# Attention rounds skewed by one, the residual added from PSUM, weight conversions spread over other stages, and the query-key product put ahead of the values

**Profiler page.** One profiled execution on the slowest core, in us unless ns is written; L12 is line 12 of the kernel. 1 busy time (PEld: TensorE's weight loads), 2 busy tenths in 40 slices (PEclk: granted clock), 3 DMA queues, 4 the chain that ended last, 5 costly groups with the idle time before them and its releaser, 6 DMA issues.

```text
span 2734.9 us, 41115 instructions; the slowest of 8 cores (2686.9 to 2734.9 us)
## 1 busy us (share of the span) xinstructions
PE 2209.2 (81%) x14908; PEld 1439.6 (53%) x14908; DVE 1022.8 (37%) x1899; ACT 807.2 (30%) x1116; POOL 691.1 (25%) x665
## 2 busy tenths in 40 slices
PE   4699977668999859884999999999999996445884
PEld 2244434445444435651767676777677775224562
DVE  3440444554234324467122222222222224545565
ACT  2123323331222313310333333333333331222332
POOL 1000001110001100001334343444344432544544
PEclk9899987999999879885999999999999998777997
DMA  9831779995057996101566565556655665777766
GB/s 179 127 41 16 78 123 170 168 169 79 1 56 91 184 159 151 54 32 35 164 195 201 193 183 173 177 185 205 197 178 186 179 138 201 240 250 232 261 233 214
DMA packets 170981, 417.05 MB, mean 152 GB/s; under 512 B 39936, under 2 KB 72720, under 8 KB 164640
## 3 DMA queue, kind: packets, MB, share of 16 engines
q0 software_dynamic: 113264, 221.91, 41.0%
q1 hardware_dynamic: 57520, 192.51, 20.1%
HBM read 546.38 MB, written 179.31 MB: 265 GB/s over the span
## 4 chain that ended last, share of the span: by engine, by line
PE 63%; DMA 15%; DVE 11%; issue 6%; POOL 3%; ACT 1%; DVEq 0%; SPq 0%; POOLq 0%; ACTq 0%
PE PS L773 20%; PE PS L795 12%; PE PS L639 8%; DMA RA<-wb,XNB 7%; PE PS L653 6%; PE PS L605 5%; PE PS L622 4%; DMA x1d<-RG 4%; PE PS L746 2%; PE PS L672 2%; DVE RG L1305 2%; POOL RV L540 2%; DVE lnb L1033 1%; PE PS L663 1%; DVE lnb L1034 1%
## 5 line engine op out<-in xcount | busy, mean ns | idle before, releaser
L773 PE MATMUL PS<-XS,RA 128*128 128x256 bf16 x5056 | 583.4, 274 | 26.7 <-DMA RA<-wb,XNB 24.8
L773 PEld LDWEIGHTS PS<-XS,RA 128*128 128x128 bf16 x5056 | 489.9, 98 | 87.7 <-issue 30.6
L495 POOL DMA_INDIRECT RA<-wb,XNB x237 | 235.1, 992 | 524.9 <-PE PS L773 247.6
L965 ACT COPY XS<-PS 128x1024 bf16<-128x1024 bf16 x190 | 192.1, 1011 | 537.5 <-PE PS L746 495.9
L795 PE MATMUL PS<-RA 128*128 128x512 bf16 x1264 | 285.6, 379 | 17.6 <-DMA RA<-wb,XNB 16.9
L1278 DVE COPY RA<-PS 128x512 f32<-128x512 f32 x158 | 109.3, 692 | 490.5 <-PE PS L795 476.4
L1270 DVE TENSOR_TENSOR RA<-RA,PS 128x512 bf16<-128x512 f32 x222 | 151.2, 687 | 336.1 <-PE PS L773 301.6
L795 PE MATMUL PS<-RM,RA 128*128 128x512 bf16 x512 | 134.9, 426 | 162.6 <-DVE RG L1297 113.6
L653 PE MATMUL PS<-RV,RA 128*128 128x512 bf16 x1024 | 249.1, 406 | 12.9 <-DVE RV L1084 12.9
L773 PE MATMUL PS<-XS,RX 128*128 128x256 bf16 x2048 | 234.6, 276 | 0.8 <-issue 0.8
L639 PE MATMUL PS<-RX,RG 128*128 128x512 bf16 x1024 | 221.3, 379 | 2.1 <-ACT RG L884 2.1
(11 more groups left out here) (180 smaller groups left out, 2287.3 us busy)
## 6 DMA issues: line engine op xcount, KB each, us to landing
yd<-RA SPq DMA_DIRECT2D x158, 512.0 KB
wb<-w POOLq DMA_DIRECT2D x48, 1024.0 KB, 16.8
RG<-x SPq DMA_DIRECT2D x32, 512.0 KB, 11.4
x1d<-RG SPq DMA_DIRECT2D x32, 512.0 KB, 6.5
RG<-x1d SPq DMA_DIRECT2D x32, 512.0 KB, 5.4
out<-RG SPq DMA_DIRECT2D x32, 512.0 KB, 4.6
RA<-x SPq DMA_DIRECT2D x16, 512.0 KB, 10.2
XS<-x SPq DMA_DIRECT2D x16, 512.0 KB, 7.7
```

The lines of the kernel that those rows point to most:

```text
L495: g.indirect_dma_start(out=dst, out_offset=None, in_=src, in_offset=bass.IndirectOffsetOnAxis(ap=col(widx, i), axis=0), bounds_check=last_ ...
L773: ins = t.matmul(bank((0 if first else 2) + j)[:, (gp % 2) * 256:(gp % 2 + 1) * 256], W[:, c0:c0 + P], XT[n % 2][:, a * 256:(a + 1) * 256] ...
L965: s.copy(blocks(XT[n % 2], DS)[:, :, q * P:(q + 1) * P], blocks(bankb(7), DS)).then_inc(s_xT, 1)
```

**Timings so far.**

| quantity | value |
|---|---|
| time, 3 runs | 2726.94, 2730.33 and 2803.43 us, median 2730.33 us |
| the profiled execution, slowest core (6): its own time, which is its span | 2734.9 us |
| spans of the 8 cores | 2686.9 to 2734.9 us |
| busy: PE, DVE, ACT, POOL | 81%, 37%, 30%, 25% |
| chain that ended last | PE 63%, DMA 15%, DVE 11%, issue 6%, POOL 3% |
| values of batch 0 begin, M begins, projection 0 begins | 41.88, 166.67, 195.25 us |
| attention of batch 0 | 368.97 to 643.2 us; rounds begin at 489.67, 506.70, 523.75 us in the chain |
| attention of batch 1 | 879.95 to 1114.14 us; late rounds begin at 1064.89, 1074.37, 1083.86 us in the chain |
| experts | 1114.14 us to the end |

**Reference program.**

```python
def layer(x):                      # x: [16, 2048, 1024] float32; ln = LayerNorm without weights
    h = ln(x)
    q, k, v = h @ Wq.T + bq, h @ Wk.T + bk, h @ Wv.T + bv
    w = softmax(q @ k.T / sqrt(1024), axis=-1)
    x = x + ln(einsum("bqk,bqd->bkd", w, v))        # summed over the queries
    t = ln(x).reshape(-1, 1024)
    score = softmax(t @ gate_w.T)                    # 16 experts: the best 2 of 4 groups, then the best 4 experts
    y = sum over the 4 experts e of a token: score_e * ((silu(t @ w1[e]) * (t @ w3[e])) @ w2[e])
    z = (silu(t @ ws1) * (t @ ws3)) @ ws2            # the shared expert, 1024 wide; an expert is 512 wide
    return x + ln(y + z)
```

**Modification.**

- Rounds: TensorE transposes the tile of batch 1 one round later (rows_T(TT + kb - 1) in round kb). VectorE takes statistics of the next tile after normalizing this one, and the inverse root for the second normalization at the head of the next round. The tiles of x keep two buffers.
- Residual: ScalarE no longer writes the first normalized result. VectorE computes x + attended * rstd from PSUM in one instruction; the subtracted mean * rstd, one number per row, is kept in `nma` and taken off in the last normalization's bias. Two `tb` buffers instead of three, one `xfT` instead of two, and rings of four for the residual rows and their stores instead of two.
- Conversions: 3 in the values of batch 0, 6 in each projection, 11 in each score stage, 6 in the attention of batch 0, 5 in the values of batch 1; before, 8 in the values of batch 0, 8 in each score stage, 16 in the attention of batch 0, 8 in the attention of batch 1.
- Order: Wq and Wk are loaded ahead of Wv and M is computed ahead of the transposes of Wv and of the values. VectorE evicts the values eight tiles behind the normalization and does the 16 key shares after them.
- The first attention round waits for the scaled values one tile at a time.

```diff
--- before.py
+++ after.py
...
@@ -191,9 +192,9 @@
         junk = XS[:].bitcast(BF16)[:, 1024:2048]
-        xr = [RG[:, i * 1024:(i + 1) * 1024] for i in range(2)]
-        tb = [RG[:, 2048 + i * 1024:2048 + (i + 1) * 1024] for i in range(3)]
-        xfT = [RG[:, 5120 + i * 1024:5120 + (i + 1) * 1024] for i in range(2)]
+        xr = [RG[:, i * 1024:(i + 1) * 1024] for i in range(4)]
+        tb = [RG[:, 4096 + i * 1024:4096 + (i + 1) * 1024] for i in range(2)]
+        xfT = RG[:, 6144:7168]
         xn2b = [RGb[:, 14336 + i * 1024:14336 + (i + 1) * 1024] for i in range(2)]
...
@@ -338,27 +339,34 @@
+            q.wait_ge(v_r, TT)
+            for gti in (TT, TT + 1):
+                q.dma_start(out=xs(gti), in_=rows(x_in, gti)).then_inc(d_x1[gti % 2], 16)
+
+            def load_residual(i):
+                q.dma_start(out=xr[i % 4], in_=rows(x_in, i)).then_inc(d_xr[i % 4], 16)
+
+            def store_xn2(i):
+                q.wait_ge(g_xb, i + 1)
+                q.dma_start(out=rows(xn2d, i), in_=xn2b[i % 2]).then_inc(d_xns[i % 2], 16)
+
             for b in range(NB):
                 q.wait_ge(t_sc, (b + 1) * TT)
-                for kb in range(2):
-                    q.dma_start(out=xr[kb], in_=rows(x_in, b * TT + kb)).then_inc(d_xr[kb], 16)
-                if b == 0:
-                    q.wait_ge(v_r, TT)
-                    for gti in (TT, TT + 1):
-                        q.dma_start(out=xs(gti), in_=rows(x_in, gti)).then_inc(d_x1[gti % 2], 16)
+                for kb in range(4):
+                    load_residual(b * TT + kb)
                 for kb in range(TT):
                     i = b * TT + kb
                     q.wait_ge(v_x1, i + 1)
-                    q.dma_start(out=rows(x1d, i), in_=xr[kb % 2]).then_inc(d_x1s[kb % 2], 16)
+                    q.dma_start(out=rows(x1d, i), in_=xr[i % 4]).then_inc(d_x1s[i % 4], 16)
                     if b == 0 and kb + 2 < TT:
                         q.wait_ge(v_r, TT + kb + 1)
                         q.dma_start(out=xs(TT + kb + 2), in_=rows(x_in, TT + kb + 2)).then_inc(d_x1[kb % 2], 16)
-                    q.wait_ge(g_xb, i + 1)
-                    q.dma_start(out=rows(xn2d, i), in_=xn2b[kb % 2]).then_inc(d_xns[kb % 2], 16)
-                    if kb + 2 < TT:
-                        q.wait_ge(s_xn2, i + 1)
-                        q.wait_ge(d_x1s[kb % 2], 16 * (i // 2 + 1))
-                        q.dma_start(out=xr[kb % 2], in_=rows(x_in, i + 2)).then_inc(d_xr[kb % 2], 16)
+                    if kb >= 1:
+                        store_xn2(i - 1)
+                        if kb + 3 < TT:
+                            q.wait_ge(s_xn2, i)
+                            q.wait_ge(d_x1s[(i - 1) % 4], 16 * ((i - 1) // 4 + 1))
+                            load_residual(i + 3)
                     if b == 1 and kb == 3:
                         q.wait_ge(t_V, NT)
...
@@ -427,9 +436,10 @@
             last_w, last_x, last_y = g.to_reg(NEXP * P - 1), g.to_reg(NTOK - 1), g.to_reg(RT * 256 - 1)
-            for h in range(2):
-                g.dma_start(out=blocks(Wv_b, DS)[:, 4 * h:4 * h + 4, :],
-                            in_=Wv[512 * h:512 * h + 512, :].rearrange("(a p) d -> p a d", p=P)).then_inc(d_wv, 16)
+            for W, dst, landed in ((Wq, Wq_b, d_wq), (Wk, Wk_b, d_wk), (Wv, Wv_b, d_wv)):
+                for h in range(2):
+                    g.dma_start(out=blocks(dst, DS)[:, 4 * h:4 * h + 4, :],
+                                in_=W[512 * h:512 * h + 512, :].rearrange("(a p) d -> p a d", p=P)).then_inc(landed, 16)
             g.memset(identb[:], 0.0)
             g.memset(identf[:], 0.0)
...
@@ -455,16 +460,23 @@
-            k = 0
-            for j in range(8):
-                g.wait_ge(t_V, 2 * j + 1)
-                convert(k)
-                k += 1
+            turns = iter(range(3 * NEXP))
+
+            def convert_next(ready, value):
+
+                g.wait_ge(ready, value)
+                convert(next(turns))
+
+            for j in (10, 13, 16):
+                convert_next(t_V, j)
             for b in range(NB):
-                for j in range(8):
-                    g.wait_ge(t_sc, b * TT + 2 * j + 1)
-                    convert(k)
-                    k += 1
+                if b == 1:
+                    for j in (1, 4, 7, 10, 13):
+                        convert_next(t_V, TT + j)
+                for j in (1, 6, 11, 16, 21, 26):
+                    convert_next(t_G, b * NCH * DS + j)
+                for j in (1, 2, 4, 5, 7, 8, 10, 11, 13, 14, 15):
+                    convert_next(t_sc, b * TT + j)
                 if b == 1:
                     g.wait_ge(v_n1, NT)
...
@@ -485,10 +497,10 @@
                         g.wait_ge(d_xns[kb % 2], 16 * (i // 2))
-                    g.tensor_copy(xn2b[kb % 2], tb[kb % 3]).then_inc(g_xb, 1)
-                    if k < 3 * NEXP:
-                        convert(k)
-                        k += 1
+                    g.tensor_copy(xn2b[kb % 2], tb[kb % 2]).then_inc(g_xb, 1)
+                    if b == 0 and kb in (1, 4, 7, 10, 13, 15):
+                        convert(next(turns))
+            assert next(turns, None) is None
             def load_w(dst, src, i, landed):
...
@@ -644,11 +645,12 @@
                 if kb == 0:
-                    t.wait_ge(v_vs, (b + 1) * TT)
-                    t.wait_ge(s_exp, (b + 1) * TT)
+                    t.wait_ge(s_exp, (b + 1) * TT - 1)
                 if kb >= 2:
-                    t.wait_ge(s_t, i - 1)
+                    t.wait_ge(v_x1, i - 1)
                 for qc in range(TT):
+                    if kb == 0:
+                        t.wait_ge(v_vs, b * TT + qc + 1)
                     for dh in range(2):
                         ins = t.matmul(bank(2 * (kb % 2) + dh), Ab[:, qc * S + kb * P:qc * S + (kb + 1) * P],
...
@@ -677,20 +679,16 @@
                     attend(b, kb)
-                    if b == 0:
-                        rows_T(TT + kb)
+                    if b == 0 and kb >= 1:
+                        rows_T(TT + kb - 1)
                     if kb >= 2:
                         gate_T(i - 2)
...
                         gate_mm(i - 3)
-
-
-            rows_T(0)
-            rows_T(1)
-            for gti in range(TT):
-                if gti + 2 < TT:
-                    rows_T(gti + 2)
-                values(gti)
+                if b == 0:
+                    rows_T(NT - 1)
+
+
             t.wait_ge(d_wq, 32)
             t.wait_ge(v_bq, 1)
...
@@ -717,6 +709,29 @@
                     ins.then_inc(t_M, 1)
+            t.wait_ge(d_wv, 32)
+            for dt in range(DS):
+                if dt == 0:
+                    t.wait_ge(s_setup, 1)
+                if dt >= 2:
+                    t.wait_ge(s_wvT, dt - 1)
+                for a in range(DS):
+                    ins = t.transpose(bankb(6 + dt % 2)[:, a * P:(a + 1) * P],
+                                      Wv_b[:, a * D + dt * P:a * D + (dt + 1) * P], identb[:])
+                ins.then_inc(t_wvT, 1)
+
+            rows_T(0)
+            rows_T(1)
+            for gti in range(TT):
+                if gti + 2 < TT:
+                    rows_T(gti + 2)
+                values(gti)
+            t.wait_ge(s_xnT, TT)
+            for j in range(DS):
+                for a in range(DS):
+                    ins = t.matmul(bank(6)[:, 3 * j:3 * j + 3], Wk_b[:, a * D + j * P:a * D + (j + 1) * P],
+                                   bq3[:, 3 * a:3 * a + 3], start=(a == 0), stop=(a == DS - 1))
+            ins.then_inc(t_b, 1)
             project(0)
             scores(0)
...
@@ -895,56 +909,64 @@
                 s.wait_ge(t_gt, i + 1)
-                if i >= 2:
-                    s.wait_ge(t_gm, i - 1)
-                s.copy(xfT[i % 2][:, 0:512], bank(4))
-                s.copy(xfT[i % 2][:, 512:1024], bank(5)).then_inc(s_xfT, 1)
+                if i >= 1:
+                    s.wait_ge(t_gm, i)
+                s.copy(xfT[:, 0:512], bank(4))
+                s.copy(xfT[:, 512:1024], bank(5)).then_inc(s_xfT, 1)
             def take_logits(i):
...
-            def normalize(b, kb):
-                i = b * TT + kb
-                sd(2 + kb % 2, (v_sta, i + 1), s_sda)
+            def normalize(i):
+                sd(4 + i % 2, (v_stb, i + 1), s_sdb)
+                s.wait_ge(v_mb, i + 1)
+                if i >= 2:
+                    s.wait_ge(t_gt, i - 1)
+                    s.wait_ge(g_xb, i - 1)
+                s.activation(tb[i % 2], xr[i % 4], AF.Identity, bias=mrstd(4 + i % 2),
+                             scale=rstd(4 + i % 2)).then_inc(s_xn2, 1)
+
+            def attended(b):
                 if b == 0:
-                    sd(kb % 2, (v_st1, TT + kb + 1), s_sd1)
-                s.wait_ge(v_ma, i + 1)
-                if i >= 3:
-                    s.wait_ge(t_gt, i - 2)
-                    s.wait_ge(g_xb, i - 2)
-                s.activation(tb[kb % 3], bank(2 * (kb % 2), 2), AF.Identity, bias=mrstd(2 + kb % 2),
```

(143 more changed lines are left out.)

**Effect.** Faster: a run takes 6.3% less time than it did.

The changed kernel takes 2561.88 us (median; the kernel before 2730.33 us), a ratio of 0.9372 with a 95% interval of 0.9331 to 0.9413. That is 168 us less, where 145 us less was forecast. The medians here are over all executions of a kernel; the ratios leave out the slow ones, in which the cores of one die took longer at a lower granted clock.

The account below looks back on a forecast made before the run. Three stretches ahead of the experts were held below TensorE's pace by waits, transfers and conversions. Gains of 66 + 59 + 12 + 8 = 145 us from 2730 us gave 2585 us, range 2540 to 2640 us.

Parts of the forecast that it names:

- the earlier start: Start of both attentions: they begin earlier, a gain of 8 us in all.
- the experts: Stage from 1,114 us on: keeps its 1,621 us.
- the skew: Attention of batch 0: transposing the next batch's tile one round later removes TensorE's wait, 87.6 us in 16 waits.
- the x load: Attention of batch 0: 7.5 us load plus 5.5 us VectorE work make 13 us rounds, 208 us, 66 us less.
- those 23 us: Attention of batch 1: start and weights, added to 16 rounds of 9.5 us; 175 us remain of 234, 59 less.
- the ring: Attention of batch 1: residual buffers double to four while eight conversions leave; no size of its own within the 59 us.
- Before the first projection: Start of kernel: weight product moves into PE's transfer waits, 19.2 us of key shares stand bare; net gain 12 us.
- The way to the other side: Attentions: 17 conversions of 10 us overrun, x loop takes 16 us; 25 us gain remains, 2705 us; within 2% had 0.06.

**Why the forecast held, and which term was mis-sized.**

The forecast was 2585 us, and the kernel takes 2562. The total is nearer than its terms: the gain was 21 us larger than forecast in the attention of batch 0, 6 in that of batch 1, 3 ahead of the scores and 4 in the earlier start, and the experts, which were to keep their time, took 11 us more and hid part of that.

The main cause of the 168 us is in the two attentions: 87 us in batch 0 and 65 us in batch 1, out of medians of 271 and 224 us. In batch 0 the cause is a closed chain that was cut, with a transfer that then had to be short; in batch 1 it is residual rows that no longer stand behind weight conversions.

**Batch 0, the mechanism was right.** The forecast said that TensorE's wait for the next batch's normalized tile, 87.6 us in 16 waits, would go with the skew. It went to 6.8 us. With the skew alone undone, TensorE waited 54.9 us in 16 waits and the 16 rounds took 227 us instead of 185: the skew is worth 42 us. The forecast gave the skew all of the wait, and that was too much: 87.6 us had become 54.9 us without it. 43 of the 87 us lie between the old rounds with few conversions (270 us) and the new rounds without the skew (227 us). In one round of each, the wait was 2.1 us shorter, since VectorE no longer takes the next tile's statistics inside it, and TensorE's transposes and gate 1.5 us shorter, at a granted clock of 1.00 instead of 0.65. Which of the other edits to the round brings this was not tried alone.

Before the change a round was attention product, wait, transposes and gate in sequence, 17.0 us, and with only the conversions taken out of the old rounds it remained 17.0 us, although the x load then landed in 4.3 us instead of 7.5. The DMA share was then 0.47 instead of 0.89: the transfers did not bound that stage, the chain of waits did.

**Batch 0, the size was wrong: the x load.** The forecast put the new round at 13 us, a loop of a 7.5 us load and 5.5 us of VectorE work, so 208 us in all; the rounds took 185 us, a round 11.7 us. The loop was the right one. With the key share and the load moved earlier in the round, VectorE's wait for x tiles fell from 28.0 to 6.5 us and the round to 10.4 us, nearly all of it TensorE's own work, although the load then took 7.8 us. The mis-sized term is the load: 7.5 us was read beside 15 conversions that took 55% of the DMA time, and most of them were about to leave. It took 5.1 us. The work behind it was 6.1 us by the timeline, not 5.5, which took a little of that back. With the conversions put back beside the new rounds, the load took 9.1 us and the round 15.2, again the load and some 6 us of work. So both parts are needed in batch 0: the conversions' leaving is worth nothing with the old rounds (271 to 270 us) and 48 us with the new ones (233 to 185 us).

**Batch 1.** The forecast was 175 us, from rounds of 9.5 us and 23 us for the start and the shared expert's weights; it took 159 us, so that those 23 us were 7 (159.3 - 16 x 9.5). Taking eight conversions out of the old rounds brought 49 us, the new rounds with the conversions still in place 38 us, both together 65 us: the two overlap, since both serve the same wait of VectorE for residual rows: 90.4 us before, 14.1 us with the eight conversions gone alone, 29.8 us with the new rounds alone, 11.7 us with both (each on the slowest core). The 16 us by which the 23 were too many are what the ring of four is worth: with a ring of two the stretch took 175 us, the forecast's own figure. The forecast named the ring and gave it no term.

**Before the first projection.** The forecast weighed the product moved into idle time against 19.2 us of key shares that would stand bare, and came to 12 us of gain, of which it showed no sum; 28.5 us of product less 19.2 is 9. The key shares stood bare for 18.6 us of TensorE's wait, and the gain up to the scores was 15 us. The changed kernel with the conversions put back has 9 of them (241.5 us, 250.5 before) and the conversions' new turns alone bring 5 (245.3 us in the old kernel), so that 12 came near in part by luck: the conversions had no term there. One wait was missed: the product waited 20.4 us for ScalarE, which takes the roots of eight x tiles, each as its tile lands, before it evicts the vector that the product stands behind. Whether those 20 us would be a gain was not tried.

**The earlier start of the attentions** gave 6.8 us in each batch (117.3 to 110.5 us of scores), 13.6 us against 8 forecast; the values and projection of batch 1 took back some 2 us. **The way to the other side** was that conversions overrun from the scores into the attentions and make rounds of 16 us, which would leave 25 us of the gain. Its sum did not follow from its terms: 16 rounds of 16 us are 256 us, 18 less than before, and with the 12 and 8 us from elsewhere 38 us would remain even if batch 1 gained nothing. The overrun was small: the conversions' queue moved 1.25 MB in the first 30 us of the attention of batch 0, ahead of the first of the conversions planned there, and the round was 11.7 us. **The experts** were to keep their time; the 11 us more there are unexplained, and they are the one stretch that went the other way.

**What to carry to other kernels.**

Where a stage shows both a busy DMA and an engine that waits in every round, walk round the loop of one round first: a transfer that is not in the loop is free until the loop is cut, and then it may be the next loop, as the x load was here. A duration read before a change is a duration beside the old neighbours; when the same change takes half of them away, the term must be priced without them. And a load that is issued early enough may take long: 7.8 us in a round of 10.4 cost less than 5.1 us had in one of 11.7. Parts of a change that serve the same wait do not add: 49 and 38 us came to 65 in one stage. Parts that each undo one of two limits can be worth more together: 1 and 38 us came to 87 in another.

**What the runs showed of the hardware that was not expected.**

VectorE's normalization of an x tile from SBUF took 0.81 us in all 16 rounds before. After the change it falls at the same time as GpSimd's bf16 copy, and its mean is 1.08 us in batch 0. The group's row in the changed kernel (busy us, mean ns):

```profile
L1073 DVE TENSOR_SCALAR XNB<-XS,lnm 128x1024 bf16<-128x1024 f32 x16 | 17.2, 1075 | 3.0 <-DVE lnm L1062 2.8
```

The two instructions in one round, in order of time:

```profile
450.09 1.04 POOL L500 CAST RG<-RG 128x1024 bf16<-128x1024 f32 x1 [9.35 <-ACT RG L927]
...
450.52 1.16 DVE L1073 TENSOR_SCALAR XNB<-XS,lnm 128x1024 bf16<-128x1024 f32 x1 [0.18 <-DVE lnm L1062]
```

In another round the cast began earlier against it:

```profile
475.65 1.04 POOL L500 CAST RG<-RG 128x1024 bf16<-128x1024 f32 x1 [11.89 <-ACT RG L927]
...
476.43 0.81 DVE L1073 TENSOR_SCALAR XNB<-XS,lnm 128x1024 bf16<-128x1024 f32 x1 [0.53 <-DVE lnm L1062]
```

Where the two overlapped by 0.61 us the normalization took 1.16 us, and where they overlapped by 0.26 us or not at all it took 0.81. In all 15 rounds with an overlap, on each of the 8 cores, it ended 0.54 to 0.56 us after the cast ended, whenever it had started. So only the overlap beyond some 0.26 us was paid for, and that in full: the rest of the instruction ran as if it had waited for the cast's end. The Trainium skill, page "SBUF — State Buffer", section "SBUF: two separate sides", says that VectorE and GpSimd share a pair of ports as an exclusive lock: a GpSimd instruction, or a VectorE instruction in a mode that uses two ports or with two SBUF inputs, has the pair for its whole length if it starts first, and the other is blocked. The trace agrees with a block until the cast's end, with the 0.54 to 0.56 us above. Which mode the normalization runs in is not in these rows, and the profile's spans of GpSimd are rough, so the 0.26 us may be off.

The landing time of the same x load of 512 KB in the attention of batch 0 goes with the conversions beside it, but not with them alone. Beside 14 of them it took 9.1 us in the new rounds and beside 15 of them 7.5 us in the old ones; beside 5 of them it took 5.1 us in the new rounds, 4.3 us in the old ones, and 7.8 us where it was issued earlier in the new round.
